# Cross attention over four key segments: key stacks of batches 2 and 3 built one batch at a time, x loaded without doubled rows, batch 0 waiting for one mask block

## The edit

Three things, and new order tables for all engines. Keys: batches 0 to 3 are each stacked by six copies of one batch; batches 4 and 5, and 6 and 7, stay in pairs. x: its third block has 64 rows of its own; before, these stood twice to fill 128 partitions, now they are loaded once to partitions 0 to 63 by a DMA of their own, and GpSimd writes the low part to partitions 64 to 127. Minus ones: batch 0's scores wait for slot 0's block, and the wait for slot 1's block stands at batch 2.

```diff
-LD_X = ((31,), (111,), (236,), (433,), (522,), (734,), (789,), (1085,))
+LD_X = ((35,), (102,), (296,), (337,), (535,), (684,), (751,), (1001,))
-LD_SHIFT = ((600, 715),)
+LD_SHIFT = ((576, 693),)
-K_LOAD = (
-    (369, 382, 388, 394, 401, 407), (455, 466, 477, 490, 503, 516), (533, 552, 574, 581, 587, 594), (), ...
+K_LOAD = (
+    (369, 375, 381, 388, 394, 401), (423, 440, 453, 459, 466, 479), (490, 496, 509, 528, 544, 581), (608, 698, 704, 715, 740, 789),
...
             def load_x(b, _):
...
-                sp.dma_start(x_sb[:, b % 2, :, :], source["x_t"][b:b + 1, :, :, :].rearrange("o p c q -> (o p) c q")).then_inc(x_in[b % 2], 16)
+                sp.dma_start(x_sb[:, b % 2, 0:2, :], source["x_t"][b:b + 1, :, :, :].rearrange("o p c q -> (o p) c q")).then_inc(x_in[b % 2], 16)
+                sp.dma_start(x_sb[0:P // 2, b % 2, 2, :], source["x_last"][b:b + 1, :, :].rearrange("o p q -> (o p) q")).then_inc(x_in[b % 2], 16)
...
-                if b < 2:
-                    dst, src = k_stack[row:NROW:NTERM, e, :, b, :, :], k_blk[:, part, b, :, :]
+                if b < HALF:
+                    dst, src = k_stack[row:NROW:NTERM, e, :, b % 2, :, :], k_blk[:, part, b, :, :]
...
-                elif b % 2 == 0 or b == 1:
-                    pe.wait_ge(k_in[b // 2 % KR], 16 * NTERM * (b // 4 + 1))
+                elif b < HALF or b % 2 == 0:
+
+                    pe.wait_ge(k_in[b // 2 % KR], 16 * NTERM * {1: 1, 2: 1, 3: 2, 4: 2, 6: 3}[b])
...
                     if b == 0:
                         pe.wait_ge(load_in["shift0"], 16)
+                    if b == 2:
                         pe.wait_ge(load_in["shift1"], 16)
...
             def high_x(b, _):
-                act.wait_ge(x_in[b % 2], 16 * (b // 2 + 1))
+                act.wait_ge(x_in[b % 2], 32 * (b // 2 + 1))
...
-                nc.scalar.activation(x_hi[:, :, :], x_sb[:, b % 2, :, :], ACT.Copy).then_inc(x_high, 1)
+                nc.scalar.activation(x_hi[:, 0:2, :], x_sb[:, b % 2, 0:2, :], ACT.Copy)
+                nc.scalar.activation(x_hi[0:P // 2, 2, :], x_sb[0:P // 2, b % 2, 2, :], ACT.Copy).then_inc(x_high, 1)
...
-                nc.gpsimd.tensor_tensor(x_hi[P // 2:P, 2, :], x_sb[P // 2:P, b % 2, 2, :], x_hi[P // 2:P, 2, :], ALU.subtract).then_inc(x_low, 1)
+                nc.gpsimd.tensor_tensor(x_hi[P // 2:P, 2, :], x_sb[0:P // 2, b % 2, 2, :], x_hi[0:P // 2, 2, :], ALU.subtract).then_inc(x_low, 1)
```

All other tables are new too; two of them, the second pass of scores and the sums of exponentials, for batch 0:

```diff
-    (754, 758, 772, 776, 786, 799, 803, 813, 826, 831), ...
+    (718, 720, 730, 735, 741, 746, 752, 757, 764, 772), ...
-DENS = ((853,), (990,), (1127,), (1307,), (1483,), (1601,), (1755,), (1858,))
+DENS = ((790,), (903,), (1046,), (1224,), (1402,), (1520,), (1676,), (1782,))
```

More of the change, by code:

```diff
@@ L68 @@
 FIRST_PAIRS = 10
-LD_TXT = ((7, 12, 16, 21),)
-LD_X = ((31,), (111,), (236,), (433,), (522,), (734,), (789,), (1085,))
[L74 to L82, removed]
-LD_SHIFT = ((600, 715),)
[L84 to L90, removed]
+LD_TXT = ((7, 12, 16, 26),)
@@ L91 @@
+LD_X = ((35,), (102,), (296,), (337,), (535,), (684,), (751,), (1001,))
+LD_IP = ((31,),)
+LD_SMALL = ((54,),)
+LD_ORDER = ((49,),)
+LD_OTH = ((76,),)
+LD_LATE = ((114,),)
+LD_IDENT = ((45,),)
+LD_DEN = ((674,),)
+LD_BCAST = ((746,),)
+LD_HALVES = ((21,),)
+LD_SHIFT = ((576, 693),)
+LD_WV = ((59,),)
+LD_WV_IP = ((257,),)
+LD_WV_OBJ = ((598,),)
+LD_WV_OTH = ((593,),)
+LD_WO = ((412,),)
+LD_BIAS = ((729,),)
+V_STORE = ((291, 407, 436, 485, 603, 670, 679, 711, 724),)
 Q_LOAD = (
-    (309, 322, 333, 346, 353, 375), (414, 420, 426, 442, 449, 484), (496, 509, 527, 539, 546, 563), (838, 844, 851, 857, 864, 870),
@@ L93 @@
-    (960, 966, 987, 993, 1000, 1006), (1145, 1151, 1158, 1164, 1170, 1177), (1292, 1305, 1312, 1318, 1324, 1331),
-    (1470, 1476, 1483, 1489, 1496, 1513),
+    (305, 311, 318, 324, 331, 346), (416, 429, 447, 472, 503, 515), (522, 550, 557, 563, 570, 587), (777, 783, 796, 802, 809, 815),
+    (878, 884, 902, 908, 915, 921), (1038, 1059, 1065, 1072, 1083, 1089), (1186, 1206, 1225, 1244, 1251, 1257),
+    (1388, 1394, 1400, 1407, 1413, 1431),
 )
 K_LOAD = (
-    (369, 382, 388, 394, 401, 407), (455, 466, 477, 490, 503, 516), (533, 552, 574, 581, 587, 594), (), (1012, 1019, 1025, 1032, 1038, 1044),
@@ L98 @@
-    (), (1254, 1260, 1267, 1273, 1280, 1286), (),
+    (369, 375, 381, 388, 394, 401), (423, 440, 453, 459, 466, 479), (490, 496, 509, 528, 544, 581), (608, 698, 704, 715, 740, 789),
+    (928, 934, 940, 947, 953, 960), (), (1172, 1179, 1212, 1219, 1232, 1238), (),
 )
-M_LOAD = ((709,), (778,), (976,), (1134,), (1299,), (1464,), (1608,), (1712,))
+M_LOAD = ((663,), (733,), (891,), (1053,), (1200,), (1381,), (1527,), (1634,))
 INV_STACK = (
-    (929, 941, 949), (1051, 1066, 1074), (1198, 1212, 1219), (1369, 1381, 1394), (1540, 1582, 1589), (1669, 1684, 1691), (1830, 1836, 1843),
-    (1920, 1932, 1940),
-)
@@ L105 @@
[L105 to L114, removed]
+    (844, 856, 864), (966, 972, 995), (1115, 1153, 1161), (1281, 1297, 1304), (1459, 1473, 1487), (1584, 1611, 1622), (1730, 1749, 1755),
@@ new lines @@
+    (1838, 1855, 1862),
+)
+V_LOAD = ((821, 831, 897), (), (1010, 1078, 1096), (), (1322, 1327, 1332), (), (1618, 1647, 1651), ())
+RES_LOAD = ((826,), (870,), (1317,), (1438,), (1534,), (1642,), (1782,), (1906,))
+OUT_STORE = ((1134,), (1313,), (1497,), (1604,), (1744,), (1869,), (2002,), (2029,))
+FIRST_AT = ((96, 122, 148, 161),)
+IP_AT = ((187, 203, 239),)
+SMALL_AT = ((316,),)
+TURN_AT = ((337,),)
+LATE_AT = ((378, 395, 533),)
+V_AT = ((265, 283, 360, 432, 465, 487, 510, 598, 699),)
+Q_AT = ((219, 229, 255), (327, 340, 350), (413, 422, 451), (554, 564, 578), (627, 656, 670), (819, 833, 882), (938, 952, 1145), (1208, 1248, 1325))
@@ L115 @@
 MAX_AT = (
-    (466, 489, 512, 534, 566), (592, 615, 648, 671, 696), (738, 763, 790, 817, 845), (941, 961, 981, 1016, 1054),
-    (1097, 1120, 1157, 1190, 1213), (1239, 1258, 1278, 1301, 1329), (1398, 1421, 1450, 1479, 1529), (1554, 1577, 1597, 1623, 1648),
+    (460, 483, 506, 528, 550), (574, 594, 616, 637, 666), (685, 713, 737, 760, 780), (858, 878, 898, 927, 974),
+    (1015, 1039, 1074, 1108, 1134), (1158, 1178, 1198, 1218, 1277), (1316, 1340, 1376, 1398, 1448), (1472, 1496, 1516, 1542, 1564),
@@ L118 @@
 )
-MT_AT = ((689,), (742,), (957,), (1114,), (1263,), (1443,), (1589,), (1697,))
+MT_AT = ((642,), (710,), (867,), (1035,), (1182,), (1364,), (1508,), (1618,))
 SCORES = (
[4 rows of a table removed]
[4 rows of a table added]
 )
-DENS = ((853,), (990,), (1127,), (1307,), (1483,), (1601,), (1755,), (1858,))
+DENS = ((790,), (903,), (1046,), (1224,), (1402,), (1520,), (1676,), (1782,))
 NORMS = (
[4 rows of a table removed]
[4 rows of a table added]
 )
 ATTENDS = (
-    (1066, 1101, 1151), (1162, 1266, 1284), (1379, 1425, 1461), (1468, 1540, 1585), (1703, 1732, 1743), (1826, 1847, 1885),
-    (1940, 1963, 1974), (2016, 2040, 2049),
-)
@@ L137 @@
[L137 to L157, removed]
-)
-Q_MID = (
-    (272, 291, 342), (367, 408, 414), (455, 475, 484), (614, 617, 645), (696, 707, 784), (988, 998, 1001), (1066, 1109, 1288),
-    (1318, 1361, 1481),
-)
-MAX_HIGH = ((588,), (716,), (869,), (1085,), (1233,), (1368,), (1559,), (1671,))
@@ L164 @@
-MAX_MID = ((620,), (725,), (913,), (1101,), (1248,), (1385,), (1573,), (1688,))
-MT_COPY = ((700,), (749,), (966,), (1124,), (1274,), (1454,), (1599,), (1703,))
-EXPS = (
[4 rows of a table removed]
-)
[L172 to L177, removed]
-)
@@ L197 @@
-INVERT = ((905,), (1022,), (1159,), (1337,), (1516,), (1641,), (1787,), (1897,))
-NORMALISE = (
[4 rows of a table removed]
-)
-FINISH = ((1194, 1216), (1372, 1382), (1551, 1572), (1682, 1698), (1804, 1820), (1925, 1938), (2014, 2074), (2089, 2101))
-X_LOW = ((214,), (296,), (379,), (504,), (616,), (852,), (1000,), (1265,))
-K_LOW = ((236, 243, 254, 270, 283, 317, 363, 426, 441, 661),)
-Q_LEFT = (
-    (264, 277, 324), (353, 401, 407), (448, 455, 477), (578, 590, 637), (689, 696, 734), (957, 964, 985), (1059, 1087, 1258),
-    (1311, 1353, 1452),
-)
@@ L211 @@
-Q_LOW = (
-    (290, 330, 347), (372, 413, 420), (461, 483, 489), (644, 650, 668), (702, 712, 789), (993, 1022, 1073), (1079, 1118, 1293),
-    (1324, 1380, 1506),
-)
-MAX_LEFT = ((596,), (720,), (874,), (1093,), (1237,), (1376,), (1563,), (1676,))
-MAX_LOW = ((656,), (730,), (918,), (1105,), (1252,), (1393,), (1580,), (1692,))
-INV_LEFT = ((929,), (1052,), (1198,), (1370,), (1541,), (1670,), (1812,), (1921,))
-INV_LOW = ((942,), (1067,), (1212,), (1387,), (1555,), (1684,), (1824,), (1933,))
-SPREAD = ((1028,), (1040,), (1225,), (1330,), (1568,), (1593,), (1781,), (1907,))
@@ L220 @@
-T_LOW = (
-    (1111, 1139, 1166), (1218, 1299, 1317), (1414, 1445, 1477), (1499, 1585, 1605), (1738, 1752, 1774), (1846, 1868, 1900),
-    (1960, 1983, 1990), (2036, 2060, 2066),
-)
-BIAS_AT = ((970,), (1124,), (1484,), (1612,), (1759,), (1853,), (1939,), (2043,))
-END = 2107
+    (985, 1020, 1070), (1081, 1186, 1204), (1303, 1351, 1380), (1387, 1459, 1503), (1631, 1654, 1667), (1743, 1773, 1806),
```

(77 more changed lines are left out.)

## The program it belongs to

```python
q = _heads(hidden_states @ to_q_w)                  # 64 x 256 x 320, 20 heads of 16
h_txt = _sdpa(q, _heads(ehs_txt @ to_k_w), _heads(ehs_txt @ to_v_w))            # 77 keys
h_obj = _sdpa(q, _heads(ehs_obj @ to_k_object_w), _heads(ehs_obj @ to_v_object_w))  # 4
h_oth = _sdpa(q, _heads(ehs_oth @ to_k_others_w), _heads(ehs_oth @ to_v_others_w))  # 4
h_ip = _sdpa(q, _heads(ehs_ip @ to_k_ip_w), _heads(ehs_ip @ to_v_ip_w))         # 35
out = _merge(h_txt) + SCALE_OBJ * _merge(h_obj) + SCALE_OTH * _merge(h_oth) + SCALE_IP * _merge(h_ip)
out = out @ to_out_w + to_out_b
out = (out + residual) / RESCALE
```

## Where the time went without the edit

| | before |
|---|---|
| measured time, median (range) | 222.88 us (222.16 to 223.18) |
| the profiled execution's own time | 223.35 us |
| its span, slowest core | 221.5 us (cores 216.6 to 221.5) |
| PE busy | 193.5 us, 87% |
| DVE, ACT, POOL busy | 144.4, 124.9, 111.2 us |
| `q_stack<-q_part` | 48 issues, 168.0 KB each, landing after 3.9 us |
| `k_stack<-k_blk`, one batch | 12 issues, 78.8 KB each, landing after 4.2 us |
| `k_stack<-k_blk`, two batches | 18 issues, 157.5 KB each, landing after 4.6 us |

### One profiled run, no edit

The page is one execution under the profiler, slowest core; times in us unless marked ns, Lnnn a source line. Parts: engine busy times, 40 slices in busy tenths (PEclk is TensorE's granted clock), DMA queues, the critical chain, the costliest instruction groups (busy, mean ns, idle before and its releaser), DMA issues.

```text
span 221.5 us, 5076 instructions; the slowest of 8 cores (216.6 to 221.5 us)
## 1 busy us (share of the span) xinstructions
PE 193.5 (87%) x1906; PEld 151.2 (68%) x1906; DVE 144.4 (65%) x263; ACT 124.9 (56%) x293; POOL 111.2 (50%) x166
## 2 busy tenths in 40 slices
PE   0669999999958497999989999999999999989884
PEld 0559988989847365666755976886787658555543
DVE  3436551267546554347978997999787975769752
ACT  3356776651544384497773894577693867721230
POOL 0003898894377213169683477526373434636260
PEclk9996999999988965699999999999999999999999
DMA  5999727999997819918953648464820370402203
GB/s 120 281 298 346 242 89 198 210 230 275 228 276 141 212 56 231 243 53 195 201 142 91 161 155 222 98 200 85 189 93 28 102 192 1 136 22 95 62 0 118
DMA packets 25215, 34.98 MB, mean 158 GB/s; under 512 B 3192, under 2 KB 21200, under 8 KB 25168
## 3 DMA queue, kind: packets, MB, share of 16 engines
q1 hardware_dynamic: 24184, 32.09, 55.3%
q10 hardware_dynamic: 1008, 2.58, 4.0%
HBM read 16.08 MB, written 3.85 MB: 90 GB/s over the span
## 4 chain that ended last, share of the span: by engine, by line
PE 43%; DMA 15%; SPq 11%; DVE 9%; POOL 7%; ACT 7%; issue 6%; ACTq 1%; POOLq 0%; DVEq 0%
PE t_ps L810 8%; PE t_ps L781 7%; PE r_ps L797 7%; DMA q_stack<-q_part 6%; DMA wip_land<-in_wk 5%; PE a_ps L745 4%; PE b_ps L770 4%; SPq L532 4%; SPq L544 3%; DVE p_sb L1043 3%; PE t_ps L823 3%; DMA v_rows<-v_tmp 2%; POOL k_blk L1071 2%; DVE m_sb L1029 2%; PE t_ps L826 2%
## 5 line engine op out<-in xcount | busy, mean ns | idle before, releaser
L1043 DVE TENSOR_TENSOR p_sb<-r_ps,p_sb 120x512 f32<-120x512 f32 x80 | 52.1, 684 | 12.8 <-PE r_ps L797 12.5
L1029 DVE TENSOR_REDUCE m_sb<-a_ps 128x8 f32<-128x616 f32 x80 | 45.9, 615 | 22.2 <-PE a_ps L745 22.0
L923 ACT ACTIVATE p_sb<-b_ps 120x512 f32<-120x512 f32 x80 | 45.7, 598 | 12.4 <-PE b_ps L770 11.9
L770 PE MATMUL b_ps<-q_stack,k_stack 108*120 108x256 bf16 x160 | 31.7, 296 | 4.8 <-DMA k_stack<-in_k_shift 2.2
L797 PE MATMUL r_ps<-inv_stack,bcast_sb 96*120 96x256 bf16 x160 | 30.8, 284 | 2.3 <-DVE p_sb L1043 2.1
L1119 POOL TENSOR_TENSOR att_lo<-t_raw,att_hi 128x256 fp32r<-128x256 f32 x24 | 17.5, 732 | 26.4 <-ACT t_raw L953 26.3
L745 PE MATMUL a_ps<-k_stack,q_stack 96*128 96x120 bf16 x320 | 25.2, 225 | 3.3 <-DVE m_sb L1032 1.6
L797 PEld LDWEIGHTS r_ps<-inv_stack,bcast_sb 96*120 96x120 bf16 x160 | 16.4, 132 | 15.5 <-DVE p_sb L1043 8.3
L770 PEld LDWEIGHTS b_ps<-q_stack,k_stack 108*120 108x120 bf16 x160 | 19.0, 142 | 10.8 <-ACT p_sb L923 4.4
L745 PEld LDWEIGHTS a_ps<-k_stack,q_stack 96*128 96x128 bf16 x320 | 20.5, 103 | 6.8 <-issue 3.3
L1063 POOL TENSOR_TENSOR x_lo<-x_sb,x_hi 128x512 fp32r<-128x512 f32 x8 | 10.5, 1317 | 28.9 <-ACT x_hi L867 28.7
(11 more groups left out here) (121 smaller groups left out, 396.9 us busy)
## 6 DMA issues: line engine op xcount, KB each, us to landing
q_stack<-q_part SPq DMA_DIRECT2D x48, 168.0 KB, 3.9
x_sb<-in_x_t SPq DMA_DIRECT2D x8, 384.0 KB, 5.5
k_stack<-k_blk SPq DMA_DIRECT2D x18, 157.5 KB, 4.6
xres<-in_x SPq DMA_DIRECT2D x8, 320.0 KB, 3.5
out<-xres SPq DMA_DIRECT2D x8, 320.0 KB, 2.3
inv_stack<-inv_part SPq DMA_DIRECT2D x24, 64.0 KB, 2.3
q_stack<-m_t SPq DMA_DIRECT2D x8, 126.0 KB
v_rows<-v_tmp SPq DMA_DIRECT2D x6, 160.0 KB, 5.2
```

Source lines behind the costliest of these rows:

```text
L770: last = nc.tensor.matmul(pair(b_ps, n)[:, h, :], key_slot(b, 2 * u + h), q_stack[:, i, 2 * u + h, :], start=True, stop=True)
L923: nc.scalar.activation(p_pair(n), pair(b_ps, n), ACT.Exp, scale=SCALE).then_inc(exp_done, 1)
L1029: nc.vector.tensor_reduce(dst(first, first + 1), src[:, :, :, at:at + n], AX.X, ALU.max)
L1043: nc.vector.tensor_tensor(p_pair(n), pair(r_ps, n), p_pair(n), ALU.mult).then_inc(p_done, 1)
```

## Expected

TensorE is busy almost without a gap from about 100 us, so only the set-up before can gain: 2.2 + 1.9 + 1.3 + 1.8 - 1.2 = 6.0 us off 222.88, giving 216.9 us, range 213.5 to 221.0.

## On the chip

Faster: a run takes 1.5% less time than it did.

The ratio of after to before is 0.985, 95% interval 0.981 to 0.989: faster by 1.5%, or 3.3 us of 222.88, so 219.5 us. The ratio leaves out runs in which one die lay over 1% behind the other and runs over 1.5% above the fastest of their kernel; of the 21 runs after that is 3 and 13 more, the profiled one (223.15 us) among the 13, so that the ratio rests on 5 of them. The plain medians of all 21 runs each are 221.79 and 222.99 us, a gain of 1.2 us or 0.5%. The forecast was 216.9 us (213.5 to 221.0): the direction is right, and the gain is a good half of the 6.0 us forecast by the ratio and a fifth of it by the plain medians.

The account below looks back on a forecast made before the run.

Parts of the forecast that it names:

- The mask wait: Batch 0's first score matmul: no longer waiting for the second block of minus ones, issued at 71.6 us, saves 2.2 us.
- The clock: Stretch before and at the scores: a shorter gap shortens the time at 1.2 GHz, saving 1.8 us of a possible 4.2.
- The fewer bytes of x: Set-up before 75 us: five x loads shrink from 384 to 320 KB, 0.33 MB less, saving 1.3 us.
- the issues: Set-up, in-order queue: about two extra x issues at roughly 0.6 us each cost 1.2 us.
- The split of the keys: Full DMA stretch from 50 to 70 us: 0.48 MB of key copies leave it, at 250 GB/s saving 1.9 us.
- The sum as a whole: Set-up before about 100 us: all savings added, less the cost of extra x issues, give 6.0 us.
- the rest shifts as a whole: Kernel behind the set-up: everything simply moves earlier by what the set-up gains.
- The other side: Batches 1 to 3: 14 extra issues delay loads, TensorE starves and its clock drops, 224 us; chance of slower 0.06.

## Looking back

### Why the prediction was half right

**Outcome and main cause.** The kernel went from 222.88 to about 219.5 us (ratio 0.985, 0.981 to 0.989). By the plain medians of 21 runs each it went from 222.99 to 221.79 us, 0.5%. The main cause, as far as it is shown, is the moved mask wait together with the new order: batch 0's scores no longer wait for a block that leaves the queue 4 us behind what they need. Neither does it alone. The new order with none of the three parts measured 1.003 (0.998 to 1.008). The moved wait in the old order measured 0.999 (0.995 to 1.004). The new order with everything but the moved wait measured 0.996 (0.992 to 1.001), so by the ratios the wait is worth 1.1%, 2.5 us, of the 1.5% there; the plain medians of all runs, 223.00 and 221.79 us, give it 1.2 us. The rest, from 1.003 to 0.996, came with the fewer bytes of x and the split of the keys together, and those two intervals overlap. A kernel with the new order and the moved wait but neither of the two savings wasn't run, so it isn't shown that the wait pays without them.

The slowest core of a run varies a lot, so here are medians over all recorded runs, of the slowest core, of the mean over a run's eight cores, and of the time at the lower clock level, 1.2 of 2.4 GHz, in the whole run (2 x span x (1 - granted clock), mean of the cores). The runs before are those taken beside the other kernels; the 21 runs before behind the ratio 0.985 have no record by core:

| us | runs | slowest core | mean core | low |
|---|---|---|---|---|
| before | 38 | 223.5 | 219.2 | 17.6 |
| before, mask wait moved | 11 | 223.6 | 219.3 | 17.6 |
| new order alone | 10 | 224.1 | 219.4 | 15.5 |
| after, mask wait put back | 10 | 223.0 | 218.0 | 15.0 |
| after, x doubled | 10 | 222.2 | 217.0 | 10.7 |
| after, keys in pairs | 4 | 222.2 | 217.7 | 10.4 |
| after, small segments' values behind the scores | 4 | 221.1 | 216.2 | 11.7 |
| after | 21 | 221.8 | 216.5 | 9.6 |

On the mean core the change is worth 2.7 us and the mask wait 1.5 of them, as differences between runs of different sessions. The time at the lower level falls by 5.4 us with the mask wait, by far the largest step of the table.

**The mask wait, forecast at 2.2 us.** The reading was right: batch 0 waited for a block of minus ones that only batch 2 reads, 0.8 to 2.5 us on the eight cores before. What failed is the step that took this wait off the total one for one. In the old order the maxima of batch 0 leave SyncE's queue just 0.9 us ahead of that block (69.0 and 69.9 us), and batch 1's maxima leave at about 80 us, ahead of which the sums of batch 0 can't start; with the wait moved alone, the next wait grew from 1.3 to 2.0 us and nothing was won. In the new order batch 0's maxima leave at 66.5 us and the block at 70.6 us, and with the wait put back it took 1.6 to 3.3 us on the eight cores. What it cost there, 1.2 us by the plain medians and 2.5 us by the ratios, lies around the 2.2 us forecast; that is partly luck, as the forecast had read the term from the old order, where it was worth nothing.

**The clock, forecast at 1.8 us.** The forecast said that a shorter gap shortens the stretch at the lower clock level. That direction is right, but the forecast added it to the wait as a term of its own, and the two don't add up. With the mask wait in the new order TensorE idles 2.7 us in its two waits and spends 11.6 us of 74 to 100 us at 1.2 GHz; without it, it idles 2.3 us there and spends 5.9 us at 1.2 GHz. Both figures are means of the eight cores of one profile. From the first transposes of batch 0's maxima to batch 1's sums the kernel after takes 31.8 us and the one with the wait put back 33.0 us, with TensorE busy 1.8 us less and idle 0.7 us more. So in these profiles the gain is less work at the lower clock, and not less idle time; the shorter busy time goes with 5.5 us less at the lower level on this stretch, and a part of it comes back as a longer wait for batch 1's maxima. The full price of a low microsecond, half a microsecond (40 matmuls of the sums took 4.41 us at a granted clock of 0.54 and 2.37 us at 1.00), would make 2.7 us of it; 1.1 us is what was gained up to batch 1's sums. From 74 to 100 us the new order without any part had 10.5 us low, before had 11.5, the kernel with x doubled again 5.9. The Trainium skill, in "TensorE: Matmul & The Clock Gate", section "What's actually happening", says that a gate lets a share of the clock pulses through by how busy the array has recently been. The traces agree so far: on core 7, with the mask wait put back, TensorE had idled 3.22 us up to 73.2 us, ahead of its low stretch from 75.0 to 85.2 us; after, it idled 4.46 us up to 81.1 us, and its low stretch ran from 78.4 to 85.2 us, in part through that idle time. Why the old order with the wait moved still ran 12.4 us at the lower level is not explained; two gaps were left in it, for x at about 64 us (1.6 to 2.8 us on the eight cores) and for batch 1's maxima, and they weren't tried one by one.

**The fewer bytes of x, forecast at -1.3 us and +1.2 us for the issues.** In the forecast the two nearly cancelled. With x doubled again the kernel took 0.65% (1.4 us) more by the ratios, 0.4 us by the plain medians. The intervals overlap (0.986 to 0.997, and 0.981 to 0.989), so it is indicated only that the bytes outweigh the issues; the charge of 1.2 us for the issues wasn't measured by itself.

**The split of the keys, forecast at -1.9 us.** With the keys of batches 2 and 3 in pairs again the ratio was 0.989 (0.980 to 0.998). The middle value says 0.9 us, the interval allows none. The forecast took the stretch from 50 to 70 us to be starved by full DMA engines. Their share did fall there, from about 1.03 to 0.68 on the slowest core of each profile. But from 50 us to the first transposes TensorE idled only 2.2 us before, and still 1.6 us after, on the mean of the cores. So 1.9 us, bytes divided by GB/s, was probably too high a price.

**The sum as a whole.** The terms, 6.0 us, were added as if they lay behind one another on one path; 3.3 us were measured by the ratio, and this addition failed too. The set-up did end 3.4 us earlier (first transposes of maxima at 63.8 instead of 67.2 us), but 1.6 us were given back before the first scores (73.4 instead of 75.2 us). Putting the small segments' values, where core 0 waited 4.1 us for a load, behind the scores did not bring them back (first scores at 73.3 us; ratio 0.989, 0.980 to 0.999, which doesn't settle the time): on core 7 GpSimd and the stacking of batch 0's maxima held the scores instead. The forecast that the rest shifts as a whole is compatible with what the profiles before and after show: 1.6 us at batch 0's sums, 1.7 us at the end.

**The other side.** The feared loss, a time of 224 us because 14 more issues starve batches 1 to 3, did not come. TensorE does wait longer for batch 1's maxima after (2.3 against 1.3 us), but the time fell.

### What to carry to other kernels

A wait read from the trace is worth its length only if the next one behind it lands earlier too: look up when that one's DMA was issued before taking anything off the total. Where TensorE falls to its lower clock level, look at its busy time and the time at that level over all cores, and not at the idle time alone; and see whether the slow stage ends in another wait, which hides a part of the price. And test a regenerated order and the edits it was made for separately as well as together; here the order alone and the moved wait alone each gave 0% within their intervals, while in the new order with the two savings the moved wait gave 0.5% by plain medians and 1.1% by the ratios.

### What the runs showed of the hardware

Cores of one execution with the same program differed by far more than the change: 213.4 to 221.4 us after, 211.0 to 221.5 us with x doubled. In the profile after they roughly follow the granted clock: 0.992 for the core with 213.4 us, 0.983 for 217.5, 0.976 for 219.5, 0.961 for the one with 221.4. The time of the program is that of its slowest core, there the one with most time at the lower level. So a change that takes such time off most cores can show less in the slowest: in the medians over all runs the change took 2.7 us off the mean core and 1.7 us off the slowest.

The queue of SyncE took 0.4 to 0.65 us for a typical issue whether it carried 64, 79 or 640 KB, and 0.81 to 0.91 us for the stacked maxima; no run isolates what the 14 extra issues cost.
